# Two kinds of matmul in one PSUM bank: the four low-rank ones ahead of the four of 128 rows, instead of alternating

## The edit

The four matmuls with the 16-row operand come first, then the four of 128 rows. The first one of the bank starts the accumulation and the last one ends it; the others go with start and stop off. The wait for w1_ready stands between the two groups instead of ahead of both.

```diff
-                        pe.wait_ge(w1_ready, 1)
                         pe.wait_ge(a_free, A_FREE[("w", "lora_b")])
                         for j in range(HC):
-                            nc.tensor.matmul(o[:, j * P:(j + 1) * P], wfc_sb[:, j, :], ident[:, :], start=True, stop=False)
-                            last = nc.tensor.matmul(o[:, j * P:(j + 1) * P], v_sb, loraB[:, j * P:(j + 1) * P],
-                                                    start=False, stop=True)
+                            nc.tensor.matmul(o[:, j * P:(j + 1) * P], v_sb, loraB[:, j * P:(j + 1) * P],
+                                             start=j == 0, stop=False)
+                        pe.wait_ge(w1_ready, 1)
+                        for j in range(HC):
+                            last = nc.tensor.matmul(o[:, j * P:(j + 1) * P], wfc_sb[:, j, :], ident[:, :], start=False,
+                                                    stop=j == HC - 1)
```

## What the kernel has to compute

```python
h = _bitlinear(x, w_fc) + gate * (x @ v.T @ fast_b.T @ u.T)
r = jnp.maximum(h, 0.0)
return _bitlinear(r * r, w_proj)
...
xn = _layernorm(x, axis=-1)
x = x + _L0_attn_ref(xn, ...) + _L0_ffn_ref(xn, ...)
```

## The kernel as it stood

| | us |
|---|---|
| median of three runs | 151.14 (150.56 to 151.51) |
| profiled execution, time | 150.95 |
| profiled execution, span of its instructions | 149.2 |
| PE matmuls busy | 144.6 (97%) |
| PE weight loads busy | 84.5 (57%) |
| DVE busy | 114.2 (77%) |
| ACT busy | 113.1 (76%) |
| POOL busy | 41.7 (28%) |
| mean granted clock of TensorE | 0.989 |

### Profiler output for the unedited kernel

The page is one execution under the profiler, slowest core; times in us unless marked ns, Lnnn a source line. Parts: engine busy times, 40 slices in busy tenths (PEclk is TensorE's granted clock), DMA queues, the critical chain, the costliest instruction groups (busy, mean ns, idle before and its releaser), DMA issues.

```text
span 149.2 us, 4312 instructions
## 1 busy us (share of the span) xinstructions
PE 144.6 (97%) x1812; PEld 84.5 (57%) x1812; DVE 114.2 (77%) x266; ACT 113.1 (76%) x243; POOL 41.7 (28%) x60
## 2 busy tenths in 40 slices
PE   7999999999999999999999999999999999999992
PEld 2463884643556555363544447854376247877992
DVE  1999996699999997999999999799826947401212
ACT  3159972677988998899998795499999999794110
POOL 4550184033000161508997010000000592300000
PEclk9999998699999999999999999999999999999999
DMA  4940001601000107161000010110101100101012
GB/s 123 303 117 2 4 0 29 113 4 35 0 4 4 35 0 145 28 112 35 7 2 4 0 35 4 35 42 0 35 4 35 23 17 4 35 4 37 2 35 70
DMA packets 15528, 5.70 MB, mean 38 GB/s; under 512 B 10349, under 2 KB 15381, under 8 KB 15509
## 3 DMA queue, kind: packets, MB, share of 16 engines
q1 hardware_dynamic: 15168, 5.26, 15.2%
q10 hardware_dynamic: 340, 0.17, 0.4%
HBM read 2.02 MB, written 1.05 MB: 21 GB/s over the span
## 4 chain that ended last, share of the span: by engine, by line
PE 84%; ACT 6%; DVE 4%; DMA 2%; POOL 1%; issue 1%; POOLq 0%
PE obank L1021 23%; PE bank L919 11%; PE bank L810 10%; PE bank L774 5%; PE bank L785 5%; PE bank L984 5%; PE bank L926 4%; PE bank L1031 3%; PE bank L1064 2%; PE bank L906 2%; PE bank L880 2%; DMA x_sb<-in_x 2%; PE bank L987 2%; ACT tern L642 2%; PE bank L1039 1%; PE bank L990 1%
## 5 line engine op out<-in xcount | busy, mean ns | idle before, releaser
L587 DVE TENSOR_REDUCE pm<-bank 128x1 f32<-128x512 f32 (+2 forms) x160 | 90.4, 629 | 7.3 <-PE bank L945 4.7
L704 ACT ACTIVATE Pr<-bank 128x512 f32<-128x512 f32 (+1 forms) x160 | 77.0, 569 | 8.7 <-PE bank L984 5.5
L1021 PE MATMUL obank<-Pr,V 128*17 128x128 f32 (+3 forms) x576 | 37.7, 382 | 0.0
L1021 PEld LDWEIGHTS obank<-Pr,V 128*17 128x17 f32 x576 | 12.9, 96 | 10.6 <-issue 7.2
L612 DVE TENSOR_TENSOR x_sb<-bank,x_sb 128x256 f32<-128x256 f32 x8 | 3.4, 425 | 19.9 <-PE bank L1064 19.7
L478 POOL CAST QT<-nmax 128x16 bf16<-128x16 f32 x8 | 2.0, 255 | 57.2 <-DVE nmax L592 57.2
L919 PE MATMUL bank<-xnT,w1T 128*128 128x512 f32 x32 | 17.6, 652 | 0.2 <-ACT w1T L659 0.2
L810 PE MATMUL bank<-w2T,r 128*128 128x128 f32 x128 | 16.2, 280 | 0.1
L810 PEld LDWEIGHTS bank<-w2T,r 128*128 128x128 f32 x128 | 14.9, 192 | 1.4 <-ACT Pr L704 0.9
L485 POOL TENSOR_TENSOR r<-r 128x1024 f32<-128x1024 f32 x8 | 15.0, 1898 | 0.0
L774 PE MATMUL bank<-k_sb 32*128 32x128 bf16 x256 | 14.5, 225 | 0.0
(11 more groups left out here) (114 smaller groups left out, 192.8 us busy)
## 6 DMA issues: line engine op xcount, KB each, us to landing
out_y<-x_sb SPq DMA_DIRECT2D x8, 128.0 KB, 1.8
x_sb<-in_x SPq DMA_DIRECT2D x3, 256.0 KB, 4.4
wfc_sb<-in_w_fc SPq DMA_DIRECT2D x1, 256.0 KB, 3.9
wpj_sb<-in_w_proj SPq DMA_DIRECT2D x1, 256.0 KB, 4.1
k_sb<-in_consts SPq DMA_DIRECT2D x1, 178.5 KB, 3.6
x_sb<-in_x ACTq DMA_DIRECT2D x1, 128.0 KB, 2.6
x_sb<-in_x SPq DMA_DIRECT2D x1, 128.0 KB, 2.4
vo_sb<-in_vo SPq DMA_DIRECT2D x1, 128.0 KB, 4.2
```

Of the source, the lines that this page charges most:

```text
L587: nc.vector.tensor_reduce(out=dst, in_=src, op=ALU.max, axis=AX.X).then_inc(v_free, 1)
L704: nc.scalar.activation(Pr[:, n % PSLOTS, j, 0:cols], src[:, 0:cols], ACT.Exp).then_inc(a_free, 1)
L1021: last = nc.tensor.matmul(obank[32 * h:32 * h + HD + 1, o:o + cols], values(at, HG * g + h), Pr[:, slot, h, first:first + cols], start=ste ...
```

## Expected

PE, passing through the alternating matmuls, was taken to bound the kernel between 20 and 33 us. Steps 1 and 2 give 1.0 us and the clock 1.2, 2.2 in all, for 148.9 us; range 148.2 to 150.5.

## On the chip

The kernel now needs 1.1% less time.

The changed kernel takes 148.91 us (median of ten executions, from 148.38), the kernel before 150.65 (median of ten, from 150.32). The ratio is 0.9893, with a 95% interval of 0.986 to 0.9926: 1.1% faster, about 1.6 us. Executions of the kernel before that took 153 us or more at a lower mean clock (0.966 to 0.977 where it is on record) were left out of all ratios and counts. The profiled execution of the changed kernel took 148.94 us, its span 147.1, against 150.95 and 149.2.

What follows compares the result with a forecast made beforehand.

Steps and rivals of the forecast that it cites:

- Step 1: The block of eight matmuls: first to last weight load shrinks from 3.02 to 1.85 us, gaining 1.17 us.
- third rival: Block gets slower: same-row loads wait, 0.306 us for all 15 steps, +1.6 us, 152.7 us; chance of slower 0.06.
- Step 2: Right behind the block: L947's loads come 0.97 us earlier, DVE's 1.35 us wait shrinks to 0.4, w1T copy moves 1.17.
- Step 3: Wait for w1_ready moved from the first to the fifth matmul: worth nothing, as the weights are there at 20.62.
- Step 4: Behind the block, 25.33 to 28.75 us: the clock no longer falls to half, which adds 1.2 us of gain.
- first rival: The clock falls all the same behind the block; gain between 0.5 and 1.2 us, time 150.1; chance 0.25.
- Step 5: From there to the end: the 2.2 us gain arrives whole, the R transpose staying hidden with 1.2 us cushion.
- second rival: Part of the gain given back by the R transpose or later ACT or DVE waits; 149.7 us; chance 0.09.
- fourth rival: The change does nothing because something else holds w1T; 151.1 us; chance 0.02.

Runs made afterwards that it cites:

- e3: Kernel before, still alternating, but with another 128-row weight tile in place of the 16-row one, leaving out the low-rank term; 149.94 us, ratio 0.9908.
- e1: Kernel before with alternation kept, new start and stop marks, and each 16-row matmul ahead of its 128-row one; 150.35 us, ratio 0.9969.
- e2: Kernel before reordered the other way round: four 128-row matmuls first, then the four of 16 rows; 149.54 us, ratio 0.993.
- e4: Changed kernel with five more 16-row matmuls, output unused, ahead of the block; 150.12 us, ratio 0.9972.
- e6: Kernel before reordered in pairs: two of 16 rows, two of 128, two of 16, two of 128; 149.59 us, ratio 0.9914.
- e9: The changed kernel measured once more, on another chip; 149.46 us, ratio 0.992 against the kernel before.
- e11: Changed kernel with the transposing DMA for R of each later quarter in two halves; 148.57 us, ratio 0.9862 against the kernel before.
- e12: Kernel before with the low-rank part as one 512-column matmul ahead of the four 128-row ones, plus the split transposing DMA; 149.26 us, ratio 0.9894.
- e5: Kernel before, alternating, with two matmuls of zeros added behind the mT item in PE's idle time; 150.5 us, ratio 0.9999.
- e10: Kernel before, order unchanged, with the transposing DMA for R of each later quarter in two halves; 150.98 us, ratio 1.0013.
- e7: Kernel before with the four 16-row matmuls as one of 512 columns, placed first; 148.62 us, ratio 0.987.

## Looking back

### Why the prediction was right, and where its terms were off

**The time**, 148.9, is what was measured (148.91), and faster by over 1% was the likeliest of the three. The gain was given as 2.2 us and is about 1.6 in this measurement, 1.2 in the second. The profiled pair differs by 2.0 us, 150.95 to 148.94, which looks like the 2.2; it is 1.37 + 1.15 = 2.5 us of gain less 0.48 of a later start. The steps one by one:

**Step 1** held: 1.85 us from first to last load was forecast, 1.87 measured, with 0.11 per load among the 16-row tiles. The rule that weight loads overlap running matmuls only on other row groups (the Trainium skill, "TensorE: Matmul & The Clock Gate", section "The mechanism") fails here: inside each kind the loads, on the same rows, ran 0.11 apart, and e3 shows the same with sixteen loads of 128 rows. The third rival falls with it. With the background weight buffer of the same page of the Trainium skill ("Step-by-step: what each phase is for") the trace agrees inside each kind. The 0.31 at a change in the number of rows is known from the trace alone, and its cause stays open.

**Step 2** held for what stands behind (0.31 forecast and measured), but left out what stands ahead: a 16-row tile gets in behind the maxA loads at once. e1 and e2 show it from both sides, 0.21 us. So the block gained 1.37 instead of 1.17, and DVE's first wait shrank to 0.18, not 0.4.

**Step 3** held as far as the trace goes: PE had no idle time at the moved wait.

**Step 4** nearly held in its price, and not in its weight. Price: L921 to the next load took 25.19 − 24.13 = 1.06 us, the second group came 0.85 behind the first, as forecast, DVE was late next, and the fall's whole cost was 1.16 (e1) where 1.2 was written. Weight: I set "the median of 151.14 stands 0.19 above that execution" and so counted the fall in every execution of the kernel before. Of its 53 counted executions on the chips of the experiments, 21 had a mean clock of 0.989 (median 151.12 us) and 32 had 1.00 (median 150.57). The two medians lie only 0.55 apart and not 1.16, which fits with falls in executions that began some 0.6 us sooner. With four executions in ten the term is worth about 0.4 × 1.16 = 0.5 us on average, not 1.2. This is the mis-sized term: one profile told what the fall costs and could not tell how often it comes. The cause that I chose, gaps in the loads, is not needed for it: e4's block has no such gaps, and the clock falls. What the runs do show is which block keeps the clock. With a block of at most 3.4 us none of 59 executions fell (the changed kernel, e2, e3, e6 to e9, e11, e12); with one of 4.1 us or more 11 of 41 did (e1, e4, e5, e10), beside the 21 of 53. Of the five profiles with a long block, the three that fell began soonest: in before, e4 and e5 the warming matmuls took 5.09, 4.64 and 4.85 us, while e1 and e10 kept the clock with 5.28 and 5.76. Short blocks kept it at 4.90 and 4.98 as well (e7, e6). So the first rival, that the clock falls all the same, is refuted for the executions seen. How the chip decides stays open, and so does whether the length of the block or something that goes with it counts.

**Step 5** failed in part, and this is the second rival, to which I gave 0.09. "Cushion 1.2 us: it stays hidden" was worked out from the 4.3 us of one profile. In the new kernels the landing takes up to 6.1 us in some executions, and PE waits 0.6 to 0.9 us for it (e3, e6, e9). No profile with a long block shows a late landing. The prediction took the landing time as something that does not move; the short block brings the transfer together with the 16 KB packet (table at e9). The split fits: it gains nothing in the kernel before and 0.6% in the changed one, by few executions. How many executions of the changed kernel lose by it can't be read from their times alone, since the start moves them as much; three of the first ten and all but one of the nine in e9 lie above 149.3.

Put together: block 1.37 and fall 0.5 make 1.9, less something for the late landings; the two measurements gave 1.6 and 1.2. That the number 148.9 was met to the hundredth is luck, since two errors offset: the median before was 150.65 with ten executions instead of 151.14 with three, and the gain was smaller by about as much.

The fourth rival, no effect, is out: ACT's wait for the bank went from 3.02 to 1.66 us.

### What to carry to other kernels

Look at the order of matmuls with unlike numbers of contraction rows: here a change of the number costs 0.31 us instead of a step of 0.11, and a bank that is accumulated from two kinds can be filled kind by kind, with one start and one stop. Put the kind with few rows next to other matmuls with few rows, which was worth 0.2 us at this one place. When one profile shows an event such as a fall of the clock or a landing time, ask how often it comes before its price enters a median, and read a cushion behind a DMA against its slowest landing, and ask what else the new pace makes it meet.

### What I had not expected of the hardware

Executions begin at unlike times, though the code up to the block is the same. The fourteen warming matmuls of zeros in the timeline of PE, first of e4_fill, then of e3_same_rows:

```profile
0.98 4.64 PE L818 MATMUL obank<-zeros 128*128 128x512 bf16 x14 [0.98 <-POOL zeros L421]
```

```profile
0.98 6.13 PE L818 MATMUL obank<-zeros 128*128 128x512 bf16 x14 [0.98 <-POOL zeros L421]
```

They took 1.5 us longer in one than in the other, and the maxA loads came at 20.73 and at 21.79. Behind the first FFN matmul the program repeats to 0.07 us (122.97 to 123.04 in eight profiles of six block orders and both forms of the transpose), so that an added 0.6, 0.9 or 1.2 us there has a cause that the trace names. A transposing DMA of the same size landed in 4.2 to 6.1 us, its half in 3.1 to 4.9, late only where a 16 KB instruction packet stood at its end. And 16-row matmuls in a dense row, one load every 0.11 us, did not keep the clock at 2.4 GHz in two of ten executions.
